# A gated cross-attention layer: the split of x^T on GpSimd, fewer semaphore waits on TensorE, another order of the fill work

### What is the reference?

```python
lat, med = layernorm(layernorm_plain(x)), layernorm(ctx)      # with their weights and biases
q = lat @ Wq;  k, v = split(concat(lat @ Wkv, med @ Wkv))     # 8 heads of 64, 256 + 77 keys
attn = softmax(q @ k.T * 8)                                   # per head
x = x + tanh(g_x) * (attn @ v) @ Wo
h = gelu(layernorm_plain(x) @ Wfc' + b_fc)                    # Wfc', Wpj': fake-quantised to 8 bits, plus LoRA
out = x + tanh(g_f) * (h @ Wpj' + b_pj)
```

### What was edited?

The two halves of XS move from ScalarE and VectorE to GpSimd. FILL has another order. TensorE no longer waits for the low parts of the probabilities, except at the end, and no longer for a bank taken at least one step before the last probabilities that it has waited for. K of the next row now precedes the second half of the scores, so that its first item also waits for the layout of the second half of k.

```diff
 FILL = [
-    [("PJ", -2, 0, 0), ("PJ", -2, 0, 1)],
-    [("PJ", -2, 0, 2), ("LN", 1)],
+    [("PJ", -2, 0, 0), ("LN", 1), ("PJ", -2, 0, 1), ("PJ", -2, 0, 2)],
     [("PJ", -2, 0, 3)],
     [("PJ", -2, 1, 0), ("PJ", -2, 1, 1)],
+    [("XT", 1), ("PJ", -2, 1, 2), ("XS", 1)],
     [("WO", -1, 0)],
-    [("WO", -1, 1)],
-    [("XT", 1), ("XS", 1), ("PJ", -2, 1, 2)],
-    [("YT", -1), ("PJ", -2, 1, 3)],
-    [("K", 1, 0), ("K", 1, 1), ("FC", -1, 0), ("FC", -1, 1), ("FC", -1, 2), ("FC", -1, 3)],
+    [],
+    [("WO", -1, 1), ("K", 1, 0), ("PJ", -2, 1, 3)],
+    [("K", 1, 1), ("YT", -1)],
     [("Q", 1, 0)],
+    [("FC", -1, 0), ("FC", -1, 1), ("FC", -1, 2), ("FC", -1, 3)],
     [("V", 1, 0)],
+    [("K", 1, 2)],
     [("V", 1, 1)],
-    [("K", 1, 2)],
     [("K", 1, 3)],
+    [("V", 1, 2)],
     [("Q", 1, 1)],
-    [("V", 1, 2)],
 ]
...
# GpSimd
+                        elif name == "XS":
+                            pool.wait_ge(xt_ready, tok.due(xt_ready))
+                            nc.gpsimd.tensor_copy(xt_hl[0][:, :, :], xt[:, :, :]).then_inc(pool_self, 1)
+                            pool.wait_ge(*own())
+                            nc.gpsimd.tensor_tensor(xt_hl[1][:, :, :], xt[:, :, :], xt_hl[0][:, :, :].bitcast(F32),
+                                                    ALU.subtract).then_inc(xt_split, 1)
# VectorE
-                        elif name == "XS":
-                            dve.wait_ge(hi_ready, tok.due(hi_ready))
-                            nc.vector.tensor_tensor(xt_hl[1][:, :, :], xt[:, :, :], xt_hl[0][:, :, :].bitcast(F32),
-                                                    ALU.subtract).then_inc(xt_split, 1)
# ScalarE
-                        elif name == "XS":
-                            nc.scalar.activation(xt_hl[0][:, :, :], xt[:, :, :], ACT.Copy).then_inc(hi_ready, 1)
# TensorE
-            busy = {}
+            busy, seen = {}, [-B * STEPS]
             def settle(*ks):
                 for k in ks:
                     if k in busy:
-                        busy.pop(k)
-                        pe.wait_ge(g_free[k], tok.due(g_free[k]))
+                        count = tok.due(g_free[k])
+                        if busy.pop(k)[1] + 1 > seen[0]:
+                            pe.wait_ge(g_free[k], count)
...
-            def take(k, name):
+            def take(k, name, step):
                 settle(k)
-                busy[k] = name
+                busy[k] = name, step
...
                 if n % STEPS == STEPS // 2:
-                    wait_for_k(1)
+                    if n // STEPS == B - 1:
+                        wait_for_k(1)
                     wait_for_q(1)
...
             def transposes(n):
                 pe.wait_ge(p_ready, tok.due(p_ready))
+                seen[0] = n
...
                     if name == "K" and args[0] == 0:
                         pe.wait_ge(xt_split, tok.due(xt_split))
+                        if row >= 0:
+                            wait_for_k(1)
...
# TensorE, in each step
-                    if head is not None:
-                        pe.wait_ge(pt_split, tok.due(pt_split))
                     if run_scores:
                         scores(n)
                     for item in fill:
...
                     if run_transposes:
                         transposes(n - 1)
                     if head is not None:
-                        pe.wait_ge(pt_split, tok.due(pt_split))
-                        values(parity if s >= 4 else 1 - parity, head, OUTPUT_BANK[n])
+                        if not live(n - 1):
+                            pe.wait_ge(pt_split, B * STEPS)
+                        values(n, parity if s >= 4 else 1 - parity, head, OUTPUT_BANK[n])
```

More of the change, by code:

```diff
@@ L815, in settle @@
                     if k in busy:
-                        busy.pop(k)
-                        pe.wait_ge(g_free[k], tok.due(g_free[k]))
+                        count = tok.due(g_free[k])
+                        if busy.pop(k)[1] + 1 > seen[0]:
+                            pe.wait_ge(g_free[k], count)
             def settle_stages(*names):
                 for k in range(BANKS):
-                    if k in busy and busy[k] in names:
+                    if k in busy and busy[k][0] in names:
                         settle(k)
-            def take(k, name):
+            def take(k, name, step):
                 settle(k)
-                busy[k] = name
+                busy[k] = name, step
                 return k
@@ L869, in transposes, with values @@
                 last.then_inc(pt_ready, 1)
-            def values(v_parity, head, k):
+            def values(n, v_parity, head, k):
                 if head == 0:
                     settle_stages("V")
-                take(k, "O")
+                take(k, "O", n)
                 blocks = slice(2 * (head % 2), 2 * (head % 2) + 2)
@@ L882, in values, with fill_item @@
                 last.then_inc(o_full, 1)
-            def fill_item(item, row):
+            def fill_item(item, row, n):
                 name, rel, args, k = item
@@ L893, in fill_item @@
                     for t, k in enumerate(item[3]):
-                        busy[k] = name
+                        busy[k] = name, n
                         cols = slice(t * P, (t + 1) * P)
@@ L905, in fill_item @@
                         wait_for_q(0)
-                    take(k, name)
+                    take(k, name, n)
                     tiles, width, w = (2, N, wq_hl) if name == "Q" else (1, KP, wkv_hl)
@@ L975, in fill_item @@
                 elif name == "FW":
-                    n = args[0]
-                    if n == 0:
+                    w = args[0]
+                    if w == 0:
                         pe.wait_ge(ld_lora_a, 32)
-                    pe.wait_ge(quant_ready, ffn_banks[n][2])
-                    take(k, name)
+                    pe.wait_ge(quant_ready, ffn_banks[w][2])
+                    take(k, name, n)
                     for j in range(4):
-                        if n < 4:
-                            f, t = divmod(n, DT)
+                        if w < 4:
+                            f, t = divmod(w, DT)
                             raw = wfc_in[:, 4 * f + j, t * P:(t + 1) * P]
                         else:
-                            m, t = 2 * (n - 4) + j // DT, j % DT
+                            m, t = 2 * (w - 4) + j // DT, j % DT
                             raw = wpj_in[:, t, m * P:(m + 1) * P]
@@ L995, in fill_item @@
                         for i in range(2):
-                            m = 2 * (n - 4) + i
+                            m = 2 * (w - 4) + i
                             last = nc.tensor.matmul(g_ps[k][:, i * D:(i + 1) * D], lora_a[:, D + m * P:D + (m + 1) * P],
@@ L1014, in iteration @@
                             pe.wait_ge(proj_w_lo, SPLIT_ORDER.index(item[0]) + 1)
-                        fill_item(item, b)
+                        fill_item(item, b, n)
                     if run_transposes:
```

### What did one profiled run look like?

The page is one execution under the profiler, slowest core; times in us unless marked ns, Lnnn a source line. Parts: engine busy times, 40 slices in busy tenths (PEclk is TensorE's granted clock), DMA queues, the critical chain, the costliest instruction groups (busy, mean ns, idle before and its releaser), DMA issues.

```text
span 827.3 us, 15268 instructions
## 1 busy us (share of the span) xinstructions
PE 749.3 (91%) x5378; PEld 684.8 (83%) x5378; DVE 612.0 (74%) x1693; ACT 568.8 (69%) x1441; POOL 258.4 (31%) x415
## 2 busy tenths in 40 slices
PE   4599899999999999999999999998999999999786
PEld 3478788888888888888889888988888898889676
DVE  5789778695978869596886959688686868869540
ACT  4487786767767676876768686775868677686631
POOL 1260333325032332413233341313333141332323
PEclk9889999999999999999999999999999999999887
DMA  7535143341523343152334326133432514333000
GB/s 231 142 79 133 28 115 91 95 117 40 139 56 99 91 117 96 50 142 58 85 91 121 91 60 146 48 93 85 114 91 71 139 43 104 74 98 91 21 13 13
DMA packets 76259, 74.67 MB, mean 90 GB/s; under 512 B 10917, under 2 KB 75142, under 8 KB 76182
## 3 DMA queue, kind: packets, MB, share of 16 engines
q1 hardware_dynamic: 75606, 73.16, 35.3%
q10 hardware_dynamic: 576, 0.52, 0.3%
HBM read 14.02 MB, written 4.19 MB: 22 GB/s over the span
## 4 chain that ended last, share of the span: by engine, by line
DVE 44%; PE 24%; ACT 17%; issue 5%; SPq 2%; DMA 1%; POOL 1%; POOLq 0%; ACTq 0%; DVEq 0%
DVE neg_max L658 9%; DVE probs L670 8%; ACT probs L763 7%; PE g_ps L833 6%; DVE pt_lo L606 6%; PE g_ps L835 6%; PE g_ps L834 5%; DVE ot_lo L606 4%; DVE inv_sums L668 3%; DVE v L582 3%; ACT xt L749 3%; ACT L763 2%; PE g_ps L880 2%; DVE q_stage L582 2%; ACT h L770 2%
## 5 line engine op out<-in xcount | busy, mean ns | idle before, releaser
L763 ACT ACTIVATE probs<-sp_ps,neg_max 128x333 f32<-128x333 f32 x256 | 138.2, 540 | 162.7 <-DVE neg_max L658 160.1
L658 DVE TENSOR_REDUCE neg_max<-sp_ps 128x1 f32<-128x333 f32 x256 | 126.0, 492 | 74.2 <-PE sp_ps L860 72.9
L867 PE MATMUL sp_ps<-ident,probs 128*128 128x128 f32 (+1 forms) x768 | 133.0, 282 | 17.8 <-DVE probs L670 16.2
L797 ACT ACTIVATE pt_hi<-sp_ps 128x384 fp32r<-128x384 f32 x256 | 124.6, 487 | 27.6 <-PE sp_ps L867 27.5
L606 DVE TENSOR_TENSOR pt_lo<-sp_ps,pt_hi 128x384 fp32r<-128x384 f32 x256 | 140.0, 547 | 1.2 <-ACT pt_hi L797 1.1
L860 PE MATMUL sp_ps<-k_full,q_full 128*128 128x334 f32 x512 | 133.4, 342 | 6.4 <-DMA q_full<-q_stage 6.4
L867 PEld LDWEIGHTS sp_ps<-ident,probs 128*128 128x128 f32 (+1 forms) x768 | 90.2, 144 | 49.5 <-DVE probs L670 41.2
L670 DVE TENSOR_SCALAR probs<-probs,inv_sums 128x333 f32<-128x333 f32 x256 | 109.3, 427 | 9.0
L880 PE MATMUL g_ps<-pt_hi,v 128*128 128x256 f32 (+1 forms) x384 | 108.7, 312 | 0.0
L880 PE MATMUL g_ps<-pt_lo,v 128*128 128x256 f32 (+1 forms) x384 | 97.9, 283 | 0.0
L503 POOL TENSOR_SCALAR neg_mean<-moments 128x3 f32<-128x3 f32 x16 | 3.1, 193 | 281.6 <-DVE moments L626 281.6
(11 more groups left out here) (124 smaller groups left out, 1986.8 us busy)
## 6 DMA issues: line engine op xcount, KB each, us to landing
q_full<-q_stage SPq DMA_DIRECT2D x252, 128.0 KB, 2.6
k_full<-k_stage SPq DMA_DIRECT2D x128, 167.0 KB, 3.0
x_in<-in_x SPq DMA_DIRECT2D x16, 256.0 KB
rows<-in_x SPq DMA_DIRECT2D x16, 256.0 KB, 3.3
out<-rows SPq DMA_DIRECT2D x32, 128.0 KB, 1.9
c_in<-in_ctx SPq DMA_DIRECT2D x16, 77.0 KB
rows<-in_L_xattn_Wkv SPq DMA_DIRECT2D x2, 512.0 KB, 5.1
wfc_in<-in_L_ffn_W_fc SPq DMA_DIRECT2D x1, 1024.0 KB, 8.6
```

Source lines behind the costliest of these rows:

```text
L658: nc.vector.tensor_reduce(neg_max[:, s % 4:s % 4 + 1], sp_ps[n % SHARED][:, 0:KEYS], AX.X, ALU.max, negate=True).then_inc(max_ready, 1)
L763: nc.scalar.activation(probs[s % 2][:, :], sp_ps[n % SHARED][:, 0:KEYS], ACT.Exp, bias=neg_max[:, s % 4:s % 4 + 1], accum_out=sums[:, s:s ...
L797: nc.scalar.activation(hi, source, ACT.Copy).then_inc(pt_hi_ready, 1)
L867: last = nc.tensor.transpose(sp_ps[n % SHARED][0:KROWS[c], c * P:(c + 1) * P], probs[n % 2][:, c * P:c * P + KROWS[c]], ident[:, :])
```

### How fast was the old version?

| | us |
|---|---|
| median of 3 runs | 828.68 |
| lowest, highest | 826.01, 832.02 |
| the profiled execution, its own time | 829.06 |
| its span | 827.3 |
| TensorE busy in the span | 749.3 (91%) |
| VectorE busy | 612.0 (74%) |
| ScalarE busy | 568.8 (69%) |
| GpSimd busy | 258.4 (31%) |

### What happened to the run time?

Faster: a run takes 2.9% less time than it did.

The changed kernel takes 805.0 us (median of 4 runs, 804.63 to 805.79) where the kernel before takes 828.72 us: a ratio of 0.9713, 95% interval 0.9677 to 0.9749. In the profiled executions the span falls from 827.3 to 804.0 us.

What follows compares the result with a forecast made beforehand. TensorE was taken to bound the kernel. Savings of 9.4 + 2.6 + 20 = 32 us at best were cut to about half, 17 us, less 1 at the start, giving 812 us, range 797 to 827.

Steps and rivals of the forecast that it cites:

- the 32 us that it added up: Over 680 us: 9.4 for YT's bank, 2.6 for q_full and 20 for probabilities, 32 us saved at best.
- the 2.6 us for q_full: TensorE's matmuls waited 2.6 us for q_full from 100 to 780 us; this goes, since Q's second half is last.
- halved by judgement: About half of 32 us taken, 17, as early steps stay tight for VectorE, less 1 at the start.
- TensorE bounds the kernel: Middle stretches: TensorE busy 46.5 to 47.4 of 50 us; VectorE or ScalarE time saved counts only where TensorE waits for it.
- the length of the split on GpSimd: Split of x^T on GpSimd, scaled from 512 to 668 elements: about 0.8 + 1.7 = 2.5 us.
- K does not wait for it: K follows three steps later, behind both WO groups, so GpSimd's split is hidden in all rows but the first.
- about 1 was forecast: First row: the split on GpSimd is not hidden there and costs about 1 us.
- the dropped waits bring nothing: The dropped semaphore waits were already met, so dropping them brings nothing.
- the wait of WO was to stay: TensorE's matmuls waited 11.1 us for the O banks ahead of WO; this wait stays.
- YT's wait, 9.4 us, was to go: YT waited 9.4 us for the bank taken over from XT; no longer right behind XT, it loses this wait.
- 60% of the weight loads' 32.7 us for probabilities were to go: TensorE's weight loads waited 32.7 us for probabilities from 100 to 780 us; 60% of it, 20 us, goes.

### Why was the prediction right, and in which steps it was not?

The forecast was 812 us in a range of 797 to 827, faster by over 1%; the kernel went from 828.7 to 805.0 us, a ratio of 0.9713 (0.9677 to 0.9749). The direction and the limit named were right. Most of the sum was not: of the 32 us that it added up, only the 2.6 us for q_full came, and the gain came from waits that it had left standing or not counted. It was halved by judgement, and the errors made up for each other, so that the time falls into the range by luck in good part.

**The main cause.** TensorE bounds the kernel and waits less, and this comes of the new order and the GpSimd split together. Each steady row (the 13 rows from the third to the fifteenth) takes 45.90 us where it took 47.84, 25.2 us in all. With the split put back on ScalarE and VectorE, the new order took 818.7 us (10.7 us under the kernel before, 829.4 measured beside it). With the old order put back, the GpSimd split took 835.6 us (6.2 over it). Neither part makes the 24 us alone. The listed waits of TensorE's weight loads in the 13 steady rows show what each part does (total us):

| weight loads of | before | changed | changed, split put back | changed, old order |
|---|---|---|---|---|
| the transposes of the probabilities | 27.1 | 28.1 | 40.3 | 33.0 |
| WO (output projection) | 14.6 | 0 | 0 | 14.3 |
| YT (transposes of y) | 12.5 | 13.3 | 13.2 | 12.5 |
| K | 5.6 | 0 | 0 | 8.8 |
| FC (first FFN matrix) | 5.7 | 0 | 0 | 0 |
| Q, for the layout of q | 3.7 | 0 | 0 | 3.6 |
| XT (transposes of x), for the layer norm | 0 | 6.7 | 6.4 | 0 |
| all of them | 69.2 | 48.1 | 59.9 | 72.2 |
| length of the 13 rows | 621.9 | 596.7 | 608.8 | 624.8 |

The order takes away the waits of WO, K, FC and Q. It has a step without fill work (step 5), and in it TensorE needs the next probabilities early: with the split on VectorE, which stands 1.75 us for the high part and works 0.86 us, the matmuls wait 1.23 us there in a row; with the split on GpSimd, 0.24 us. The difference is about the 0.93 us per row by which these two kernels differ. (Of WO's waits in the kernel before, 5.8 us have no releaser named by the profile.)

**Right: TensorE bounds the kernel, and only its waits count.** It is busier after the change (48.3 us in each of two stretches of 50 us, 47.4 and 46.5 before), and the run with the old order shows it from the other side: VectorE was freed of 2.75 us per row of standing and work, and the kernel was slower.

**Right: the length of the split on GpSimd, and that K does not wait for it.** 0.8 + 1.7 us were scaled from h's split; 0.74 + 1.62 were measured. From 100 to 760 us no wait of TensorE for it is listed. It is not free all the same, since it stretches one scaling of VectorE in each row by 0.87 us (last section). The first row maximum came 0.8 us later, where about 1 was forecast, but with the dropped waits put back, and the same split, it came only 0.3 us later.

**Right: the dropped waits bring nothing.** With them back the kernel took 805.2 us, with 183 more instructions in the program. The Trainium skill says (Perfetto Trace Analysis, Identifying Dependency Chains) that an instruction that waits on several engines may get EventSemaphore instructions ahead of it with the further conditions; the instruction counts agree with that. Here such waits, met before TensorE came to them, cost no time that 4 runs show.

**Right: the wait for q_full goes.** It was 2.6 us of matmuls and is 0.

**Wrong: the wait of WO was to stay.** It was the largest wait of one fill item, 11.1 us of matmuls, and fell to 0.2. With only the early part of the new order it was also 0.2 us. It came from VectorE, which in steps 1 to 3 had LN's statistics and PJ's end (the second FFN matrix) to do on top of the softmax, while TensorE had little fill work and met WO early. Moving LN alone a step up did not help: the wait of WO shrank, the matmuls' wait for probabilities went from 7.5 to 25.2 us in the 13 steady rows, and the kernel took 831.9 us. What the new order has beyond that is more TensorE work ahead of WO (the transposes of x and one more part of PJ) with none of it on VectorE. That this balance is what did it fits all runs, but no run isolates it.

**Wrong: YT's wait, 9.4 us, was to go.** The wait for XT's bank went, but YT then waited for y, 9.7 us in the same 13 rows, and the term was worth nothing. This is no older wait laid bare. One row before and one after:

```profile
425.45 0.42 DVE L636 TENSOR_TENSOR rows<-g_ps,rows 128x256 f32<-128x256 f32 x1
427.93 0.72 POOL L524 TENSOR_SCALAR rows<-rows,neg_mean,rstd 128x256 f32<-128x256 f32 x1
429.38 0.63 PE L942 MATMUL g_ps<-ident,rows 128*128 128x128 f32 x4 [0.73 <-ACTq L754]
```

```profile
418.81 0.42 DVE L642 TENSOR_TENSOR rows<-g_ps,rows 128x256 f32<-128x256 f32 x1
421.28 0.56 POOL L524 TENSOR_SCALAR rows<-rows,neg_mean,rstd 128x256 f32<-128x256 f32 x1
421.90 0.66 PE L952 MATMUL g_ps<-ident,rows 128*128 128x128 f32 x4 [0.74 <-POOL rows L524]
```

Before, y was there at 428.65 us, just when TensorE came to YT, and the bank 0.7 us later. In the new order WO's second half stands one step nearer to YT, and VectorE adds its result to the row 1.7 us after TensorE is through with it (417.1 us), where it was 0.3 us (425.2): now y comes late. With only the early part of the new order, where the steps between the two are light, the wait for y was 19.8 us.

**Wrong: 60% of the weight loads' 32.7 us for probabilities were to go.** In all it was 33.4 us afterwards (27.1 and 28.1 in the 13 steady rows). VectorE was relieved, but not where TensorE waited: in the kernel before, the split stood about 18 us behind the start of a row, and from 9 to 32 us no wait for probabilities is listed in any of the 13 rows. The waits of before stood early in the row and from 33 us on; those places fell from 27.1 to 21.1 us. In the new order the split meets the empty step, where the kernel before had no such wait: with the split on VectorE it is 19.4 us in 13 rows, with it on GpSimd 6.9. So the split did not shorten this wait against the kernel before; it kept the new order from lengthening it.

**Not counted:** K's wait for an O bank (5.3 us of weight loads) and FC's for the low part of y (5.7), both gone with the new places of K and FC, and XT's new wait for the layer norm (6.7). Together with WO's wait they stand where the prediction had YT's bank and the probabilities. The forecast gain of 16 us was halved from a sum of 32; 24 were measured.

### What carries over to other kernels?

Where several engines walk through one plan of steps, an item's place and the engine that does it are one choice: the same move to GpSimd was worth 13.7 us in the order with an empty step behind it, and cost 6.2 us in the order with long steps behind it. Before you book relief of a helper engine as a gain, look at which step of the row the bounding engine waits in: here relief in another step was worth nothing. Before you book a bank's wait as a gain, ask when the item's other operands will be there in the new order. Take a change of order by the length of a steady row, and look at the clock of the first rows before you read the total. Shifting a helper's extra work by one step, as LN's here, can merely shift the wait.

### What did the runs show of the hardware?

VectorE's scaling of the probabilities takes 0.40 us, but 1.27 to 1.29 us once in each of the 13 steady rows of the changed kernel: when it meets GpSimd's subtraction. The timeline of one row:

```profile
412.45 0.56 DVE L612 TENSOR_TENSOR pt_lo<-sp_ps,pt_hi 128x384 fp32r<-128x384 f32 x1 [0.88 <-ACT pt_hi L797]
412.63 1.62 POOL L545 TENSOR_TENSOR xt_lo<-xt,xt_hi 128x668 fp32r<-128x668 f32 x1
...
412.97 0.16 DVE L674 RECIPROCAL inv_sums<-sums 128x1 f32<-128x1 f32 x1
413.17 1.27 DVE L676 TENSOR_SCALAR probs<-probs,inv_sums 128x333 f32<-128x333 f32 x1
...
414.49 0.55 PE L875 MATMUL sp_ps<-ident,probs 128*128 128x128 f32 x3 [0.24 <-DVE probs L676]
```

GpSimd's subtraction runs from 412.63 to 414.25 us; the scaling begins at 413.17 and ends at 414.44, 0.19 us behind it, while the subtraction from PSUM and the reciprocal that fall into the same time have their usual length. TensorE's transposes then start 0.05 us later. In the run with the split on VectorE this scaling took 0.40 us. Of the 0.87 us only a part reaches TensorE: its matmuls wait 0.24 us here, its weight loads 0.52.

That the end goes by GpSimd's end shows in the kernel before and in the run with the old order as well. There one scaling of each steady row meets GpSimd's split of h. In the kernel before it takes 0.72 to 0.81 us, with the old order 1.21 to 1.27, and in both, as with x^T's split, it ends 0.18 to 0.21 us behind the GpSimd instruction that it met, in all 39 rows.

The Trainium skill (SBUF — State Buffer, Who interferes with whom) says that GpSimd and VectorE share a second pair of ports, that copies, casts and tensor_scalar operations of VectorE can use it in their two-port modes, and that whoever issues second then blocks fully until the first has finished. The trace agrees: 1.27 us against 0.40, with the end tied to GpSimd's. No run here isolates the ports as the reason.
